# Attention maxima of the first head group turned into query rows by matmuls, and the work around them reordered

### Which function is being tuned?

```python
q = x @ Wq
k, v = jnp.split(jnp.concatenate((mem, x), axis=1) @ Wkv, 2, axis=-1)
dots = jnp.einsum('bhid,bhjd->bhij', q, k) * scale
dots = jnp.where(j_idx > i_idx + mem_len, -jnp.inf, dots)
attn = jax.nn.softmax(dots, axis=-1)
out = jnp.einsum('bhij,bhjd->bhid', attn, v)
x = _layernorm(x + out @ Wout + bout)
x = _layernorm(x + ffn(x))
```

### What does the change do?

The three rows of minus the maximum are, for the first group alone, written by sixteen small matmuls (one per head and query tile, with the token-ordered maxima as stationary operand and the identity as moving one) and two ScalarE copies. As these cover the mask rows too, the stationary operand holds the tiles' one-rows as well. The selections go head by head, with the value tiles between the heads' maxima. The ones on the key side come by six small DMAs from a block of ones in the place of memsets on the key rows. Seven instead of fourteen units of the second group stand ahead of the first loop, on two banks instead of three. Looking at a weight piece and rounding it are put in separate steps, and the weight loads in other steps. The two late projections use banks 6 and 7.

```diff
-        for rows in m.K:
-            gp.memset(rows[TR:MR, :, :], 1.0).then_inc(m.ones, 1)
+        gp.memset(m.one_rows[:, :], 1.0).then_inc(m.ones, 1)
...
+        for rows, first in zip(m.K, (0, CK)):
+            for o in range(MASKED, MR):
+                sp.dma_start(rows[o:o + 1, :, :], m.one_rows[:, first:first + rows.shape[2]]).then_inc(m.one_ld, 16)
...
-    BANK = (4, 5, 0, 1, 4, 5, 4, 5)
+    BANK = (4, 5, 0, 1, 4, 5, 6, 7)
...
-    sel_plan = [(h, n, first, cols) for h in range(HG) for n, first, cols in ((0, 0, CK), (2, 0, 512))]
-    sel_plan += [(h, n, 0, 512) for h in range(HG) for n in (4, 5)]
+    sel_plan = sum([early_keys(h) for h in range(3)], []) + queries_and_late_keys(0) + queries_and_late_keys(1)
+    sel_plan += early_keys(3) + queries_and_late_keys(2) + queries_and_late_keys(3)
...
-    FRONT = 14
+    FRONT = 7
...
-    load_slots = [(0, si) for si in range(4, NSP)] + [(1, si) for si in range(NSP)] + [(2, si) for si in range(NSP)]
-    LOAD_DURING = {slot: [i] for i, slot in enumerate(load_slots[0:len(WEIGHT_PIECES)])}
-    LOOK_DURING = {(1, si): [ACT_PIECES[si - 4]] for si in range(4, 8)}
+    load_slots = [(0, si) for si in (4, 8, 9)] + [(n, si) for n in (1, 2) for si in (0, 1, 2, 3, 8, 9)] + [(3, si) for si in range(7)]
+    LOAD_DURING = {slot: [i] for i, slot in enumerate(load_slots)}
+    LOOK_DURING = {(1, si): ACT_PIECES[(si - 2) // 2] for si in range(2, NSP)}
...
+        for pr in range(2):
+            act.wait_ge(rows_mm, pr + 1)
+            act.activation(Q[TR:MR, 2 * pr:2 * pr + 2, :], m.ps[TR:MR, 2 + 2 * pr:4 + 2 * pr, :], ACT.Copy).then_inc(mr[0], 1)
...
+        def first_max_rows():
+            pe.wait_ge(mx, 5)
+            for h in range(HG):
+                for i in range(NO):
+                    mm = nc.tensor.matmul(m.ps[TR:MR, 2 + h, P * i:P * i + P], m.first_rows[:, NO * h + i, 0:MR - TR],
+                                          m.ident_bf[:, :], start=True, stop=True, tile_position=(0, TR))
+                if h % 2:
+                    mm.then_inc(rows_mm, 1)
...
-        m.queries_and_late_keys(pe, 0)
+        m.select_rows(pe, 6, 10, 4)
+        pe.wait_ge(m.sel_cp, 8)
         for h in range(HG):
-            if h + 1 < HG:
-                m.queries_and_late_keys(pe, h + 1)
-            pe.wait_ge(m.sel_cp, 2 * HG + 2 * h + 2)
             for u in range(NU // HG * h, NU // HG * (h + 1)):
                 unit(0, u)
-        m.late_values(pe)
-        pe.wait_ge(red, NU - 4)
+            if h == 0:
+                m.late_values(pe, 4, 6, 10)
+                m.select_rows(pe, 10, 14, 6)
+                pe.wait_ge(m.sel_cp, 10)
+            if h == 1:
+                m.late_values(pe, 6, 8, 14)
+                m.select_rows(pe, 14, 16, 8)
+                pe.wait_ge(m.sel_cp, 14)
+            if h == 2:
+                pe.wait_ge(m.sel_cp, 16)
+        m.late_values(pe, 8, 10, 16)
         m.late_queries_and_keys(pe)
-        pe.wait_ge(m.v_cp, m.v_tiles)
-        max_rows(0)
-        pe.wait_ge(m.r1, m.units)
+        first_max_rows()
```

More of the change, by code:

```diff
@@ L148, in convolution @@
     m.c = big.split("context_t", [2, P + HG * TAIL_PAD])
+    m.one_rows = m.O[0:H, :, :, :].rearrange("p q h d -> p (q h d)").bitcast(BF16)[:, 0:KE]
     m.x1h = transposed.take("x1t_high", [P, 2, L], F32R)
@@ L188, in convolution @@
     m.ones = sem("one_rows_ready")
-    m.fixed_ld = sem("one_and_mask_rows_loaded")
+    m.fixed_ld = sem("mask_rows_loaded")
+    m.one_ld = sem("one_rows_loaded")
     a_dn = sem("exponentials_done")
@@ L265, in sync @@
         sp.dma_start(m.wo[2][:, :, :], a["Wout"].rearrange("(k p) n -> p k n", p=P)).then_inc(m.wo_ld, 16)
+        sp.wait_ge(m.ones, NO + 2)
+        sp.wait_ge(y_ad, 4)
+        for rows, first in zip(m.K, (0, CK)):
+            for o in range(MASKED, MR):
+                sp.dma_start(rows[o:o + 1, :, :], m.one_rows[:, first:first + rows.shape[2]]).then_inc(m.one_ld, 16)
     def gpsimd(gp):
@@ L292, in gpsimd @@
         gp.memset(m.mxp[:, :, :, :], LOWEST).then_inc(pool, 1)
-        gp.wait_ge(pool, 12)
+        gp.memset(m.first_rows[:, :, :], 0.0).then_inc(pool, 1)
+        gp.wait_ge(pool, 13)
+        for i in range(NO):
+            gp.memset(m.first_rows[:, i::NO, i:i + 1], 1.0).then_inc(m.ones, 1)
+        gp.wait_ge(m.ones, NO)
         for h in range(HG):
             gp.memset(m.VT[32 * h:32 * h + TAIL, :, 32 * h + DH:32 * h + 32], 1.0).then_inc(pool, 1)
-        for rows in m.K:
-            gp.memset(rows[TR:MR, :, :], 1.0).then_inc(m.ones, 1)
-        gp.wait_ge(m.ones, 1)
-        gp.memset(m.K[0][TR:MR, :, M:CK], 0.0).then_inc(m.ones, 1)
-        gp.wait_ge(m.ones, 3)
+        gp.memset(m.one_rows[:, :], 1.0).then_inc(m.ones, 1)
+        gp.wait_ge(m.ones, NO + 1)
+        gp.memset(m.one_rows[:, M:CK], 0.0).then_inc(m.ones, 1)
+        gp.wait_ge(m.ones, NO + 2)
         heads = m.ident_bf[:, :].rearrange("p (d h) -> p h d", d=DH)[:, 0:HG]
@@ L355, in scalar @@
             if n:
-                act.wait_ge(pool, 17)
+                act.wait_ge(pool, 18)
             act.activation(high[:, :, :], raw[:, :, :], ACT.Copy).then_inc(w_hi, 1)
@@ L632, in projections, with early_keys, queries_and_late_keys @@
     SEL_BANK = (6, 7)
-    sel_plan = [(h, n, first, cols) for h in range(HG) for n, first, cols in ((0, 0, CK), (2, 0, 512))]
-    sel_plan += [(h, n, 0, 512) for h in range(HG) for n in (4, 5)]
+    def early_keys(h):
+        return [(h, 0, 0, CK), (h, 2, 0, 512)]
+    def queries_and_late_keys(h):
+        return [(h, 4, 0, 512), (h, 5, 0, 512)]
+    sel_plan = sum([early_keys(h) for h in range(3)], []) + queries_and_late_keys(0) + queries_and_late_keys(1)
+    sel_plan += early_keys(3) + queries_and_late_keys(2) + queries_and_late_keys(3)
     v_mm = sem("v_matmul_done")
@@ L641, in projections @@
     m.units, m.v_tiles = UNITS, len(v_plan)
-    m.pool_steps = 13 + HG
+    m.pool_steps = 14 + HG
     m.sel_cp, m.selections = sel_cp, len(sel_plan)
@@ L681, in sync @@
             load_keys(g, 0, 1, 2)
-        m.load_max_rows(sp, 0)
         for n in (6, 7):
@@ L747, in scalar @@
         first_part(act, 5)
+        second_part(act, 4)
         selected(act, 0)
-        selected(act, 1)
-        second_part(act, 4)
-        selected(act, 2)
         second_part(act, 5)
-        for i in range(3, m.selections):
+        for i in range(1, 10):
             selected(act, i)
-        for n in range(4, 10):
+        for n in range(4, 6):
+            v_copy(act, n)
+        for i in range(10, 14):
+            selected(act, i)
+        for n in range(6, 8):
+            v_copy(act, n)
+        for i in range(14, 16):
+            selected(act, i)
+        for n in range(8, 10):
             v_copy(act, n)
@@ L758, in scalar @@
         first_part(act, 7)
-        second_part(act, 6)
-        second_part(act, 7)
     def vector(v):
@@ L834, in second_half, with selections, late_values @@
         pe.wait_ge(v_cp, 4)
-        for i in range(2 * HG):
+        for i in range(6):
             select(pe, i)
-    def queries_and_late_keys(pe, h):
-        for i in range(2 * HG + 2 * h, 2 * HG + 2 * h + 2):
+    def selections(pe, first, last, values):
+        pe.wait_ge(v_cp, values)
+        for i in range(first, last):
             select(pe, i)
-    def late_values(pe):
-        pe.wait_ge(sel_cp, len(sel_plan))
-        for n in range(4, 10):
+    def late_values(pe, first, last, selected):
+        pe.wait_ge(sel_cp, selected)
+        for n in range(first, last):
             v_tile(pe, n)
     def late_queries_and_keys(pe):
+        pe.wait_ge(v_cp, len(v_plan))
         for n in range(6, 8):
             qk_tile(pe, n)
-    m.queries_and_late_keys, m.late_values, m.late_queries_and_keys = queries_and_late_keys, late_values, late_queries_and_keys
+    m.select_rows, m.late_values, m.late_queries_and_keys = selections, late_values, late_queries_and_keys
     return dict(sync=sync, gpsimd=gpsimd, scalar=scalar, vector=vector, context=context, first_half=first_half,
@@ L920, in attention @@
     mr = [sem(f"max_rows_loaded_{n}") for n in range(NG)]
+    rows_mm = sem("first_max_rows_turned")
     nat = sem("max_scores_done")
@@ L984, in units_at @@
         return [(g, u) for g, u in units if g < NG]
-    bank_of = [i % 6 if i < NU else (0, 1, 6)[i % 3] if i < NU + FRONT else i % 2 for i in range(NG * NU)]
+    bank_of = [i % 6 if i < NU else i % 2 for i in range(NG * NU)]
     bank_before = [max([j for j in range(i) if bank_of[j] == bank_of[i]], default=None) for i in range(NG * NU)]
@@ L995, in attention @@
     FREE = (0, 3)
-    load_slots = [(0, si) for si in range(4, NSP)] + [(1, si) for si in range(NSP)] + [(2, si) for si in range(NSP)]
-    LOAD_DURING = {slot: [i] for i, slot in enumerate(load_slots[0:len(WEIGHT_PIECES)])}
-    LOOK_DURING = {(1, si): [ACT_PIECES[si - 4]] for si in range(4, 8)}
```

(66 more changed lines are left out.)

### What does the profiler show before the change?

How to read it: one execution, slowest core, us unless ns; L and a number is a source line. 1 busy time by engine, 2 the same in 40 slices (tenths; PEclk the granted TensorE clock), 3 DMA queues, 4 the chain that set the end, 5 groups by cost and what they waited for, 6 DMA issues and landing times.

```text
span 318.6 us, 5486 instructions; the slowest of 8 cores (311.9 to 318.6 us)
## 1 busy us (share of the span) xinstructions
PE 250.6 (79%) x2158; PEld 155.5 (49%) x2158; DVE 193.7 (61%) x434; ACT 137.0 (43%) x236; POOL 88.2 (28%) x106
## 2 busy tenths in 40 slices
PE   3744656668979679949859999885997999899990
PEld 3613426455429223313313432254765887688880
DVE  1859999953595835836756889965245591121026
ACT  4020352575513454517795769755462211021121
POOL 8995083032000511101102112200361334042211
PEclk9977595599997857977977999997897999999997
DMA  6231005006342324863654750000000000000001
GB/s 165 75 96 38 4 3 28 1 18 168 109 89 85 139 80 113 207 233 135 206 194 137 242 152 2 0 3 2 1 4 2 0 0 0 4 0 0 2 0 67
DMA packets 13464, 22.33 MB, mean 70 GB/s; under 512 B 3418, under 2 KB 9626, under 8 KB 13434
## 3 DMA queue, kind: packets, MB, share of 16 engines
q10 hardware_dynamic: 4672, 11.78, 12.1%
q1 hardware_dynamic: 7674, 9.90, 11.5%
q0 software_dynamic: 1088, 0.22, 1.5%
HBM read 18.94 MB, written 3.13 MB: 69 GB/s over the span
## 4 chain that ended last, share of the span: by engine, by line
PE 61%; DVE 14%; ACT 8%; DMA 7%; issue 6%; ACTq 1%; POOL 0%; DVEq 0%
PE psum L1613 19%; PE psum L1234 7%; PE psum L1251 7%; PE psum L1666 6%; PE psum L1204 5%; DMA q_rows<-minus_max_rows 5%; PE psum L781 3%; DVE reward_of_first_tiles L403 3%; PE psum L562 2%; PE psum L1702 2%; DVE x L1126 2%; DMA d_fa_reward_by_group<-in_conv_rows 2%; ACT probabilities L1076 2%; PE psum L793 2%; PE psum L825 2%
## 5 line engine op out<-in xcount | busy, mean ns | idle before, releaser
L1076 ACT ACTIVATE probabilities<-psum 128x1024 f32<-128x1024 f32 (+3 forms) x72 | 51.1, 740 | 38.2 <-PE psum L1234 37.1
L1126 DVE CUSTOM_DVE_ANT_0 x<-psum,causal_mask 128x410 bf16<-128x410 f32 x64 | 39.7, 633 | 18.7 <-PE psum L1204 18.4
L1129 DVE TENSOR_REDUCE max_partial<-psum 128x1 f32<-128x512 f32 (+1 forms) x48 | 29.7, 618 | 15.4 <-PE psum L1204 14.9
L1025 POOL TENSOR_SCALAR_AFFINE_SELECT probabilities<-probabilities 128x256 f32<-128x256 f32 x32 | 14.0, 439 | 83.9 <-ACT probabilities L1076 83.9
L1204 PE MATMUL psum<-k_rows_early,q_rows 100*128 100x154 bf16 (+2 forms) x128 | 33.0, 316 | 5.0 <-DVE max_partial L1126 2.1
L1234 PE MATMUL psum<-q_rows,k_rows_early 103*128 103x512 bf16 (+1 forms) x80 | 26.2, 413 | 8.0 <-DMA q_rows<-minus_max_rows 6.4
L123 POOL TENSOR_TENSOR gated_low<-gated_raw,gated_high 128x512 fp32r<-128x512 f32 x14 | 18.0, 1289 | 48.2 <-DVE gated_high L1570 25.0
L1251 PE MATMUL psum<-probabilities,v_rows 128*32 128x512 f32 (+3 forms) x288 | 30.1, 492 | 0.2
L1613 PE MATMUL psum<-gated_low,h_T_rounded 128*128 128x512 f32 x64 | 26.2, 410 | 2.6 <-POOL gated_low L123 2.4
L1613 PE MATMUL psum<-gelu_low,h_T_rounded 128*128 128x512 f32 x64 | 25.0, 391 | 1.5 <-ACT gelu_raw L1461 1.5
L1204 PEld LDWEIGHTS psum<-k_rows_early,q_rows 100*128 100x128 bf16 x128 | 11.5, 102 | 30.0 <-DVE max_partial L1126 12.6
(11 more groups left out here) (223 smaller groups left out, 537.9 us busy)
## 6 DMA issues: line engine op xcount, KB each, us to landing
h_T_raw<-in_h_T ACTq DMA_DIRECT2D x16, 512.0 KB, 4.6
w_T_raw<-in_w_T ACTq DMA_DIRECT2D x6, 512.0 KB, 9.2
k_scratch<-parts SPq DMA_DIRECT2D x4, 384.0 KB, 5.5
x<-in_x SPq DMA_DIRECT2D x1, 1024.0 KB, 7.2
q_scratch<-parts SPq DMA_DIRECT2D x2, 384.0 KB, 9.3
k_rows_early<-k_scratch SPq DMA_DIRECT2D x3, 252.0 KB
q_rows<-q_scratch SPq DMA_DIRECT2D x3, 192.0 KB
k_rows_late<-k_scratch SPq DMA_DIRECT2D x3, 192.0 KB
```

The source lines that it names most:

```text
L1025: gp.affine_select(out=block, in_=block, compare_op=ALU.is_ge, fill=0.0, base=0, pattern=[[0, 2], [1, P]], channel_multiplier=-1).then_inc ...
L1076: act.activation(PR[:, gs % RPS, pr, :, off:512], m.ps[:, b0:b0 + 2, off:512], ACT.Exp).then_inc(e_dn, 1)
L1126: v.tensor_tensor_reduce(masked[k % 2][:, 0:width], bank, m.mask[:, mask:mask + width], 1.0, LOWEST, ALU.add, ALU.max, mxp[:, h, tiles, c] ...
L1129: v.tensor_reduce(mxp[:, h, tiles, c], bank.rearrange("p (a b) -> p a b", a=number), AX_X, ALU.max).then_inc(red, 1)
```

### What were the times without the change?

| | |
|---|---|
| Time, median of 3 runs | 320.87 us (320.56 to 322.23) |
| The profiled execution's own time | 320.33 us |
| Span in that profile, slowest core | 318.6 us (cores: 311.9 to 318.6) |
| TensorE busy | 250.6 us (79%) |
| VectorE busy | 193.7 us (61%) |
| ScalarE busy | 137.0 us (43%) |
| GpSimd busy | 88.2 us (28%) |
| TensorE's granted clock by core | 0.863 to 0.889 |
| From 80 to 100 us: TensorE, VectorE busy | 17.60, 16.25 us |
| From 100 to 120 us: TensorE, VectorE busy | 14.92, 10.00 us |
| From 120 to 140 us: TensorE, VectorE busy | 17.27, 14.08 us |
| From 140 to 160 us: TensorE, VectorE busy | 16.98, 11.49 us |

### What happened to the run time?

Run time went down by 6.4%.

The changed kernel took 303.69 us (median of 4 runs, 300.79 to 315.21) against 321.55 us of the kernel before; the ratio is 0.936 (95% interval 0.927 to 0.945). The prediction was 312.8 us with a range of 307 to 318.5: the direction is right, the gain is more than twice what was forecast.

A forecast was written before the change was run, and what follows sets the result against it. It took one serial chain as the bound: TensorE's values and late projections, first group's maxima, their way into query rows, scores. Loop start 12 us earlier, about 6 staying, plus 2 for looks gave 8 us: 312.8 us, range 307 to 318.5.

The forecast's parts named there:

- The loop starts 12 us earlier: First score loop: VectorE finishes maxima, remainders and seven second-group maxima so it starts near 106 us, 12 us earlier.
- The new way into the query rows: First group's maxima into the query rows: sixteen small matmuls and two ScalarE copies, estimated at 2.5 us, replace an 8.69 us transfer.
- The maxima were to end only a little later: First group's maxima, with selections and values between heads: delayed a little, started earlier, still ending near 99.5 us.
- the units were to set the loop's start: VectorE before the first loop: two remainders (0.69 us each) and seven maxima (some 0.7 us each) put its start near 106.
- About half of that goes back: First loop, 35 maxima instead of 28: 5 to 6 us more until the second group's transfer lands; about 6 us stay.
- later weight loads should cost nothing: Weight loads moved to later steps: claimed to cost 0 us.
- The looks: Looks at the weights, in the chain with 1.15 and 1.04 us per slot: spreading them should add 2 us of gain.
- the path (values, late projections, maxima, rows, scores): Serial chain up to the first scores, said to bound the kernel where the change acts; first scores at 113.6 us before.
- the second group's transfer decides the first loop's end: First loop: the second group's rows still take a transfer, 7.41 us from 134.59 to 142.0 in the kernel before.
- the way to a slower kernel: VectorE starved over 4 us between heads, second transfer no earlier, late weights stalling the last stage: about 323 us; slower 0.07.
- its 8 us: Whole kernel: forecast gain, about 6 us kept at the first loop plus 2 us from spreading the looks.

### Why was the prediction right in its direction and wrong in its size?

There is no single main cause: the time fell from 321.55 to about 301 us, the median span of the cores by 18.4 us, and four parts of similar size make that up, three of which the prediction had at zero or too small. By stretches of the eight cores, they are 4.0 us at the start (memsets that no longer hold VectorE), some 6 us between the first group's maxima and its scores (matmuls for a DMA, of which about 3 were lost again as the maxima took longer), 5.8 us in the second group's loop (looks spread; undone alone, 5.4 us came back), and 4.2 us in the feed-forward layers (code that moved). The spaced weight loads are the fifth: they paid for the seven units that the first loop took on, 6.3 us when undone alone.

- **The start was not in the sum.** The prediction began at the value tiles and left out that two GpSimd memsets of 9.05 and 7.01 us became small DMAs. The first of them stood beside VectorE's d_on_diagonal, which took 8.90 us with it and 2.29 without; with the memsets put back alone it took 8.61 us, and the first part sums came 4.0 us later. The Trainium skill, page SBUF — State Buffer, section SBUF: two separate sides, calls the port pair of VectorE and GpSimd an exclusive lock that is held for a whole instruction; the trace agrees, as VectorE's operations ended 0.1 us after the memset.
- **"The loop starts 12 us earlier" was too much.** The prediction let the first loop start when VectorE has done the first group's maxima, two remainders and seven units of the second group. The first products with values came 9.2 us earlier, but 4.0 to 4.4 of those are the start; from the first unit to the first products the gain is 5 us (34.9 to 30.0). The new way into the query rows was sized well: from the first of the sixteen matmuls to the end of the second copy it took 2.65 us on every core, forecast 2.5, and with the rows by DMA alone the way from the minimum to the first scores took 10.9 us instead of 4.7. Two other steps failed. The maxima were to end only a little later for the values and selections between heads; from the first unit to the minimum VectorE took 18.8 us instead of 15.9. And the units were to set the loop's start, where ScalarE did: behind the row copies (1.93 us) it has two copies for the projections and a table load (1.15 and 1.28 us), so that its first exponential came 2.3 us after the first scores, and not 1.1 as before, when these ran while the transfer was waited for. The last of the seven units stands behind scores that wait for that exponential, and VectorE waited 2.28 us for it.
- **"About half of that goes back" did not happen, because a term was missing.** The loop did take on seven more units, and from the first products to the end of the first group took 27.2 us against 25.9: 1.3 us went back instead of 5 to 6. With the weight loads put back in their old steps it took 33.5 us, so 7.6 us would have gone back. The step that failed is "later weight loads should cost nothing": they gained, since the row transfer took 2.3 to 3.6 us instead of 5.1 to 8.1 once fewer loads of 512 KB were in flight beside it, and 4.3 to 10.3 with the loads put back alone.
- **The looks were mis-sized**, 2 us forecast, 5.4 measured with the looks put together again alone (27.8 us for the second group's loop, against 22.4). The prediction counted ScalarE's own entries in the chain. It didn't count that TensorE stands 4.2 us for exponentials instead of 0.8, nor that its granted clock over that loop is 0.87 to 0.94 instead of 1.00.
- **The feed-forward layers were taken as untouched.** Their source is, but TensorE's program ahead of them grew by 31 instructions. Before, every core stood 2.2 to 2.8 us ahead of the third matmul of the first hidden layer, and seven of them were granted a mean clock of 0.62 to 0.69 in the 4.5 us behind it; 31 idle instructions in the kernel before removed that, took 4.2 us off the hidden layers and 2.8 us off the time (318.94 against 321.73 us). The Trainium skill, page Runtime: NRT & Kernel Launch, section Instruction fetch mechanics, says that a taken branch whose target is not at hand waits for its fetch. The branch around the layer's second form is taken here, an instruction transfer begins with the stand on every core, and the run changed nothing but these instructions and with them the place of the code behind; that the stand is a wait for code is inferred from this. The wait's name in the trace was not its cause: the low part that the third matmul needs was done some 10 us before on every core.
- **Right were** the path (values, late projections, maxima, rows, scores), that the second group's transfer decides the first loop's end, and that the way to a slower kernel was unlikely: VectorE did starve between heads, by about 3 us, and TensorE's list of work hid it. With the values put behind the maxima alone VectorE was done 2.8 us earlier, and yet the first scores came 0.9 us later, counted from the first unit. That what it argued for came near its 8 us is chance: some 5 us at the loop's start less 1.3, and 5.4 for the looks, make about 9, where its sum was 12 less 6 and 2.

The parts do not add up as single prices: memsets, looks and loads undone one at a time cost 8, 10 and 8 us against 301 us, more than the 18 to 20 us of the whole leave for them beside the rows and the code. Some of this is the clock and the second transfer, which differed from run to run in stretches where nothing was changed, and loads and looks share one loop. The shares above are therefore read from the stretch in which each part acts. Seven units in the place of fourteen, the order of the selections and the banks were not undone alone; what each of them is worth stays open.

### What carries over to other kernels?

Read a diff for what it takes off an engine that is not on the critical path: GpSimd work beside VectorE, and bulk loads beside a small transfer that someone waits for, had prices of 4 and 6 us here that no share of busy time shows. Side work on an engine that feeds TensorE is best spread over the steps that have slack, since a stand of TensorE was paid twice here, as time (4.2 us) and as clock (0.87 to 0.94 instead of 1.00). And where a wait named in the trace has a releaser that was long done, and a branch is near, shift the code by some idle instructions before you believe the name.

### What did the runs show of the hardware that was not expected?

- A GpSimd memset of 7 partitions by 10752 bf16 took 9.05 us, and VectorE operations of 0.42 and 2.29 us, started beside it, ended 0.1 us after it.
- A row transfer of 12 KB took 2.3 to 3.6 us in the changed kernel, with few loads beside it, and 4.3 to 10.3 us with more loads of 512 KB in flight on another queue.
- TensorE's 128x512 matmul took 0.39 us at a granted clock of 1.00 and 0.63 us at 0.50, its lower level, which followed a stand of 2.28 us; the clock was full again about 3 us after the work went on.
- A program longer by 31 instructions that do nothing was 0.9% faster (ratio 0.991, 0.987 to 0.995).
